# Expert weights loaded in two parts, and a denser pace for one mixer and its router, in a two-layer vision block

**Profile.** The page is one execution under the profiler, slowest core; times in us unless marked ns, Lnnn a source line. Parts: engine busy times, 40 slices in busy tenths (PEclk is TensorE's granted clock), DMA queues, the critical chain, the costliest instruction groups (busy, mean ns, idle before and its releaser), DMA issues. The chain is left out here.

```text
span 1260.1 us, 17861 instructions
## 1 busy us (share of the span) xinstructions
PE 1037.3 (82%) x5852; PEld 868.3 (69%) x5852; DVE 732.1 (58%) x1378; ACT 474.9 (38%) x987; POOL 389.2 (31%) x302
## 2 busy tenths in 40 slices
PE   6825798779879988789847998899779998999964
PEld 4513687669877788779846676668658786887742
DVE  5777667977556568676574433765375343443225
ACT  3351136423223244324503435634443443443332
POOL 1144136424531214212103333632233433334210
PEclk9976788899989998899978999999899998999985
DMA  9317248666785476664732247535562787986249
GB/s 286 133 39 248 72 144 285 216 204 224 258 273 194 160 269 214 250 244 184 264 154 67 105 166 284 189 133 185 217 241 79 266 302 282 343 308 237 89 163 329
DMA packets 96356, 261.58 MB, mean 208 GB/s; under 512 B 9944, under 2 KB 50872, under 8 KB 80400
## 3 DMA queue, kind: packets, MB, share of 16 engines
q1 hardware_dynamic: 54680, 147.44, 32.7%
q10 hardware_dynamic: 27832, 67.91, 16.0%
q0 software_dynamic: 13760, 45.10, 10.2%
HBM read 168.59 MB, written 91.82 MB: 207 GB/s over the span
## 5 line engine op out<-in xcount | busy, mean ns | idle before, releaser
L571 POOL TENSOR_TENSOR sb_ring<-sb_raw,sb_ring 128x1024 fp32r<-128x1024 f32 x48 | 126.9, 2651 | 246.7 <-ACT sb_ring L1122 246.7
L627 PE MATMUL ps<-sb_xnH,sb_ring 128*128 128x288 f32 x512 | 168.0, 328 | 37.1 <-DMA sb_ring<-w_dram 16.9
L911 PE MATMUL ps<-sb_w,sb_xtH 128*128 x344 | 154.2, 448 | 22.6 <-DVE sb_hh L1725 12.7
L594 POOL DMA_INDIRECT y_dram<-sb_ysb,sb_target x86 | 87.4, 1016 | 250.1 <-ACT sb_ysb L1212 241.2
L628 PE MATMUL ps<-sb_xnH,sb_ring 128*128 128x288 f32 x512 | 158.2, 309 | 0.0
L629 PE MATMUL ps<-sb_xnL,sb_ring 128*128 128x288 f32 x512 | 158.0, 309 | 0.0
L1718 DVE TENSOR_TENSOR sb_xtL<-ps,sb_xtH 128x512 fp32r<-128x512 f32 x86 | 59.4, 691 | 141.1 <-ACT sb_xtH L1192 141.0
L913 PE MATMUL ps<-sb_w,sb_xtH 128*128 x344 | 139.0, 404 | 0.0
L912 PE MATMUL ps<-sb_w,sb_xtL 128*128 x344 | 138.5, 403 | 0.0
L627 PEld LDWEIGHTS ps<-sb_xnH,sb_ring 128*128 128x128 f32 x512 | 103.4, 202 | 43.9 <-DMA sb_ring<-w_dram 18.5
L585 POOL DMA_INDIRECT sb_xs<-xn_dram,sb_source x86 | 87.7, 1019 | 64.1 <-DVE sb_source L1637 39.2
(11 more groups left out here) (221 smaller groups left out, 2295.7 us busy)
## 6 DMA issues: line engine op xcount, KB each, us to landing
w_dram<-sb_ring SPq DMA_DIRECT2D x48, 1024.0 KB, 6.7
sb_w<-w_dram SPq DMA_DIRECT2D x48, 1024.0 KB, 9.4
sb_ring<-w_dram ACTq DMA_DIRECT2D x24, 1024.0 KB, 6.6
sb_raw<-in_w_ffn SPq DMA_DIRECT2D x24, 512.0 KB, 4.4
sb_raw<-in_w_ffn SPq DMA_DIRECT2D x48, 256.0 KB, 4.5
sb_X<-in_x SPq DMA_DIRECT2D x16, 576.0 KB, 8.8
xn_dram<-sb_XN ACTq DMA_DIRECT2D x18, 512.0 KB, 3.3
sb_g<-y_dram ACTq DMA_DIRECT2D x18, 512.0 KB, 7.1
```

Of the source, the lines that this page charges most:

```text
L571: pool.tensor_tensor(to[:, 1, :], raw[:, r % 2, :], to[:, 0, :].bitcast(f32), ALU.subtract)\
L594: pool.indirect_dma_start(y_dram[h], bass.IndirectOffsetOnAxis(ap=target[:, h, m:m + 1], axis=0), ysb[:, r, :], None).then_inc(y_stored[r] ...
L627: pe.matmul(out_ap, w[0], xh, start=start, stop=False)
L911: pe.matmul(PS[:, 1, :], xtH[:, i % 2, k, :], wh, start=k == 0, stop=False)
```

**Starting point.**

- median of 3 runs: 1266.95 us (1263.74 to 1269.08)
- the profiled execution, its time: 1262.27 us
- its span in the trace: 1260.1 us
- TensorE matmul busy: 1037.3 us, 82%
- TensorE weight load busy: 868.3 us, 69%
- VectorE busy: 732.1 us, 58%
- ScalarE busy: 474.9 us, 38%
- GpSimd busy: 389.2 us, 31%
- granted TensorE clock, mean: 0.915

**Task.**

```python
x = x + conv_ref(_ln_c(x), L0...)          # patch means, in_W, conv, scan over 9 steps x 16 states, out_W, upsample
t = t + _L0_ffn_ref(_ln_t(t), ...)         # 4 experts by token index: silu(gate) * up, then down
x = x + conv_ref(_ln_c(x), L1...)
# _L1_ffn_ref
logits = hs @ router_gate.T
probs = softmax(logits); topk_scores, topk_idx = top_k(probs, 2)
topk_scores = topk_scores / sum(topk_scores)
x = hs[token_slots]                        # rows sorted by expert
inter = inter + where(m, x, 0) @ expert_gate_up[e]      # 512 x 512, e = 0..7
h = up * silu(gate)
out_rows = out_rows + where(m, h, 0) @ expert_down[e]   # 256 x 512
out = zeros.at[token_slots].add(out_rows * scores_sorted[:, None])
```

**Modification.** There are two parts. `tight` no longer stretches the scans (one step a slot, before two steps in three slots), and takes the router's tiles two to a slot, so that its steps from 67 on lie 12 slots earlier than before. And the gate/up pieces of an expert have a semaphore of their own, apart from the down piece: gate/up is loaded as soon as the last tile of the expert two before has had its gate/up projection (`g_up`), the down piece once that tile has had its down projection (`d_ready`). TensorE waits for each where it uses it. Before, all three pieces waited for `d_ready` and were signalled together.

```diff
 def tight(k):
-    return spread(k) - max(0, min(k, 67) - 49) // 3
+    return k - max(0, min(k, 67) - 49) // 2
...
-            def load_expert(h, e):
-                for q in range(PE1):
+            def load_gate_up(e):
+                for q in range(2):
                     sp.dma_start(w1[:, e % 2, q, :].bitcast(f32),
-                                 w1_dram[e * PE1 + q].rearrange("p a n -> p (a n)")).then_inc(w1_loaded, 16)
-                sp.wait_ge(w1_loaded, 16 * PE1 * (h * E1 + e + 1))
-                sp.sem_inc(w1_ready, 1)
+                                 w1_dram[e * PE1 + q].rearrange("p a n -> p (a n)")).then_inc(gu_loaded, 16)
+
+            def load_down(e):
+                sp.dma_start(w1[:, e % 2, 2, :].bitcast(f32),
+                             w1_dram[e * PE1 + 2].rearrange("p a n -> p (a n)")).then_inc(dn_loaded, 16)
+
+            def expert_there(n):
+                sp.wait_ge(gu_loaded, 2 * 16 * (n + 1))
+                sp.sem_inc(gu_ready, 1)
+
+            def down_there(n):
+                sp.wait_ge(dn_loaded, 16 * (n + 1))
+                sp.sem_inc(dn_ready, 1)
...
-            for h in range(2):
-                for e in range(E1):
-                    if e >= 2:
-                        sp.wait_ge(source_ready, h + 1)
-                        end = sp.value_load(tile_end[0:1, h, e - 2:e - 1], min_val=1, max_val=NM)
-                        sp.wait_ge(d_ready, end + h * NM if h else end)
-                        sp.sem_inc(slot_free, 1)
...
-                    if h or e:
-                        load_expert(h, e)
+            load_gate_up(1)
+            load_down(1)
+            expert_there(1)
+            down_there(1)
+            for n in range(2, 2 * E1):
+                h, e = (n - 2) // E1, (n - 2) % E1
+                if e == 0:
+                    sp.wait_ge(source_ready, h + 1)
+                end = sp.value_load(tile_end[0:1, h, e:e + 1], min_val=1, max_val=NM) if e < E1 - 1 else NM
+                sp.wait_ge(g_up, end + h * NM if h else end)
+                load_gate_up(n % E1)
+                expert_there(n)
+                sp.wait_ge(d_ready, end + h * NM if h else end)
+                load_down(n % E1)
+                down_there(n)
...
-            def down_rows(i, slot):
+            def down_rows(i, e, slot):
                 pe.wait_ge(ht_ready, i + 1)
+                pe.wait_ge(dn_ready, e + i // NM * E1 + 1)
...
-                pe.wait_ge(w1_ready, e + h * E1 + 1)
+                pe.wait_ge(gu_ready, e + h * E1 + 1)
```

More of the change, by code:

```diff
@@ L336, in metaformer @@
             sem("oh_ready"), sem("inverted"), sem("source_ready"), sem("target_ready"))
-        w1_loaded, w1_ready, slot_free = sem("w1_loaded"), sem("w1_ready"), sem("slot_free")
+        gu_loaded, gu_ready, dn_loaded, dn_ready = (
+            sem("gu_loaded"), sem("gu_ready"), sem("dn_loaded"), sem("dn_ready"))
         xs_loaded = ring_of("xs_loaded", XSR)
@@ L464, in first_expert @@
                     sp.wait_ge(ring_stored[i % RING], stores(i))
-                for q in range(PE1):
-                    sp.dma_start(w1[:, 0, q, :].bitcast(f32), w1_dram[q].rearrange("p a n -> p (a n)"))\
-                        .then_inc(w1_loaded, 16)
+                load_gate_up(0)
+                load_down(0)
             load_images(0)
@@ L482, in _ @@
                     part.upto(s)
-            sp.wait_ge(w1_loaded, 16 * PE1)
-            sp.sem_inc(w1_ready, 1)
+            expert_there(0)
+            down_there(0)
             sp.wait_ge(used, 2 * FFN)
-            for h in range(2):
-                for e in range(E1):
-                    if e >= 2:
-                        sp.wait_ge(source_ready, h + 1)
-                        end = sp.value_load(tile_end[0:1, h, e - 2:e - 1], min_val=1, max_val=NM)
-                        sp.wait_ge(d_ready, end + h * NM if h else end)
-                        sp.sem_inc(slot_free, 1)
[L494 to L499, removed]
-                    if h or e:
-                        load_expert(h, e)
+            load_gate_up(1)
[13 more added lines that the diff above has]
+                down_there(n)
             for r in range(2):
@@ L967, in _ @@
                 if i >= 2:
-                    down_rows(i - 2, slot_of(i - 2)[1])
+                    down_rows(i - 2, *slot_of(i - 2))
                 for part in mix[h]:
@@ L973, in _ @@
             hidden_transposes(2 * NM - 1)
-            down_rows(2 * NM - 2, slot_of(2 * NM - 2)[1])
-            down_rows(2 * NM - 1, slot_of(2 * NM - 1)[1])
+            down_rows(2 * NM - 2, *slot_of(2 * NM - 2))
+            down_rows(2 * NM - 1, *slot_of(2 * NM - 1))
             Beside(combine(1, 0)).finish()
```

**Estimate beforehand.** The prediction saw two stretches of idle TensorE within reach, the border between the layers and the waits for expert weights: 1267 - 9 - 13 = 1245 us, range 1233 to 1257.

**After the run.** Run time went down by 1.2%.

The kernel takes 1250.76 us after the change (median of 4 runs, 1249.85 to 1254.85), against 1267.99 us before (median of 4, 1263.74 to 1269.08). The ratio is 0.9877, with a 95% interval of 0.9844 to 0.9909: faster by 1.2%.

A forecast was written before the change was run, and what follows sets the result against it.

The forecast's parts named there:

- The border: Between the last feed-forward matmul and the first expert matmul: the routing chain ends 12 slots sooner, net gain about 9 us.
- The gap: TensorE's 30 us between the layers should shrink to the transposes and first tile's split, about 5 us: 25 us less.
- The work moved into the feed-forward: VectorE's routing work, moved between feed-forward slots of about 1.6 us, holds back products TensorE waits for: 13 us lost.
- the packed scans: Scans packed from 27 slots into 18, where VectorE was already busy 46 of 60 us: 3 us lost.
- The waits for weights in the second half: Expert weights: gate/up may load some 9.5 us earlier, the longest wait, 5.2 us, disappears; gain about 13 us, clock included.
- the slower clock: After the weight waits the clock was at 0.68 and 0.79 of full for 8 us each, worth about 4 us.
- the rest of the expert stage stays: Beyond the weight waits, the expert stage (87.8 of 88 us busy) was to stay as it was.

**Why the prediction was right, and which term it lacked.**

The prediction was 1245 us, in a range of 1233 to 1257, and the kernel took 1250.76 us. It had forecast 22 us less and there were 17.

**The main cause of the result.** The time came from two places. With the new pace alone the kernel took 1259.12 us, 0.9935 of before: the routing chain of VectorE no longer stands between the layers, where the gap shrank from 30.3 to 5.1 us. With the split loads alone it took 1258.05 us, 0.9927 of before: TensorE no longer waits for gate/up weights in the second half of the expert stage, where it had waited 5.2 and 3.8 us. Together they give 0.9877. The split loads would give some 10 us more if they didn't also run early in the first half: with the first half's loads put back as they were, the kernel took 1240.67 us.

**The border, forecast at 9 us, was right in its sum.** The gap was to shrink from 30 us to about 5; it is 5.1 us. The work moved into the feed-forward was to hold TensorE back by 13 us and the packed scans by 3; the last feed-forward matmul came 17.2 us later (656.48 instead of 639.28 us). Net 8.1 us in the two traces. The terms of 13 and 3 us were estimates and no run measures either by itself. What the traces do split is the delay: about 7.5 us are TensorE's own matmul time, that came along with the chain (it was busy 189.4 instead of 181.9 us from 425 us to the last feed-forward matmul), 9.6 us are idle time. The forecast had put all of it down to waiting for VectorE. The time of the new pace alone (0.0065 of 1267.6, 8.2 us) is no second measure of the border: in its trace the first expert matmul came 9 us earlier and the expert stage took 5.5 us longer.

**The waits for weights in the second half, forecast at 13 us, were right too.** The tiles 58 to 60 took 10.5 us instead of 17.8, and 79 to 80 took 4.8 instead of 10.5: 13 us at these two places, of which the waits were 9.0 us (5.2 and 3.8 us) and the rest is the slower clock behind them, which was put at 4 us.

**The step that was missing is what the earlier loads run into in the first half.** The prediction said that the rest of the expert stage stays. It didn't ask what else uses the DMA engines at the new moments. In the first half the router stores 512 KB of rows at a time, and its buffers come free only when a store has landed. A load issued 3.7 us ahead of such a store stretched it from 2.96 to 9.72 us, and the wait went through ScalarE and VectorE to TensorE (4.6 us). Splitting the load made two such meetings out of one, and the load for the second half's first expert met the gathers of the tiles (3.4 us on TensorE). Tiles 31 to 44 took 107.3 us instead of 97.9. With all of the first half's loads late and whole they took 97.5 us; with only the load near tile 31 late 102.4, with only the one near tile 35 late 100.8. So the early, split loads are the cause of this loss; whether their being early or their being split does it, no run shows.

Waiting is the smaller part of it. TensorE's idle time between those tiles rose from 15.6 to 18.8 us, while its 433 matmuls took 88.5 us instead of 82.3 at a granted clock of 0.87 instead of 0.93. The two waits behind stores (8.4 us together) are hardly longer than the one before the change (7.9 us).

The cost depends on where the loads land. With the loads alone and the old pace, the same stretch took 102.2 us, with the pace alone 97.3. So neither part loses the 9.4 us by itself. That part of the loss is a matter of phase between stores and loads would fit this, and isn't shown.

The Trainium skill, page "DMA: Bandwidth & Descriptors", section "Queues, rings and completion order", says that each DMA engine takes turns packet by packet between the queue rows it has work for. The trace of the kernel after agrees in part. The store issued at 874.85 us, on ScalarE's queue (q10), behind the load of 871.13 us on SyncE's (q1): queue, packets, MB, share, first from 874.8 to 878.8 us, then, below the dots, from 878.8 to 884 us.

```profile
q1 hardware_dynamic: 145, 1.06, 70.8%
q0 software_dynamic: 110, 0.39, 26.1%
...
q0 software_dynamic: 210, 0.66, 31.8%
q10 hardware_dynamic: 271, 0.52, 26.2%
q1 hardware_dynamic: 56, 0.33, 17.0%
```

In the second stretch the three queues moved beside each other, as the Trainium skill has it. In the first, 1.06 MB of the load and 0.39 MB of GpSimd's gathers and scatters (q0) moved, and not one packet of the store. So about 4 of the store's 9.7 us passed before it began, and turns between queues don't explain them by themselves; why it began late stays open.

**What stays open.** The traces of the old pace differ among themselves. The first expert matmul starts at 669.6 us in the kernel before and at 678.3 us with the loads alone, though the two kernels do the same up to there; the six traces with the new scans gave 660.6 to 663.0 us. Most of that difference arises while the scans run, where the granted clock in 480 to 560 us was 0.87 and 0.83. Whether the new pace also makes this stretch steadier can't be told from two traces of the old. It would explain why the medians lie 17 us apart and the two profiled executions 11. Why tiles 0 to 31 take 3.6 us longer in the full change isn't settled either: with the pace alone, and joint loads, they took nearly as long (215.4 us), and with the new pace, the second half's loads early and all of the first half's late they took 212.8 us, as before.

**What to carry to other kernels.**

An earlier prefetch isn't free because its buffer is: list what else is on the DMA engines at the new moment, above all stores and gathers whose landing somebody waits for, and put the load where those are absent. Here the same early loads were worth 13 us in the half where TensorE shows no wait for a store or a gather, and cost 10 us in the half where a router stored rows.

When a gap of one engine is filled by another engine's chain, moving the chain gives back the gap less what the chain displaces: here 25 us of gap, 17 us displaced, 8 us gained. Count in what is displaced the engine's own instructions of that chain too (7.5 of the 17 us), and not only its waits.

**What the runs showed of the hardware.**

A 512 KB store with no load just ahead of it took 2.8 to 3.0 us in the lines above (the median of the 18 such stores of the kernel before is 3.3 us). It took 7.7 to 12.0 us when a weight load of 1 to 3 MB had been issued 1.4 to 3.7 us ahead of it on another queue, in all six cases shown here. In the one whose packets are shown, 4 of its 9.7 us passed before its first packet.

The waits for weights were short (5.2 and 3.8 us), but the granted clock fell to its lower level for a time behind each of them (0.68 and 0.79 on average over 8 us), which made them cost 13 us instead of 9. Between tiles 31 and 44 of the kernel after, 3.2 us more of idle time came with 6.2 us more of matmul time at a lower mean clock (0.87 instead of 0.93).
